# Block 0's gathers and sums placed inside the loop over expert groups

## The diff under test

The stage `experts` gets one slot per turn of its loop, and a new `experts_phase` sorts block 0's four gathers and four combines, and block 1's gathers, into these turns (the first two of block 1 inside the loop, the other two at its end). A gather now waits for the groups that can hold rows of its block and of those before it, `needed(s)`: 48 groups for block 0, 56 for block 1, all 104 for block 7; it reads only that part of `yg`. VectorE and ScalarE wait for all stores of the layer before attention, and GpSimd before it clears `kst1`. In the attention phases the combines of blocks 1 and 2, the projections of block 1, and in layer 1 the ffns of blocks 1 and 2, get other times.

```diff
--- before.py
+++ after.py
@@ -87,7 +87,7 @@
     if kind == "proj":
         return 2 * N_PROJ[stage[1]] + 6
     return {"weights": 1, "route": 19, "scatter": 4, "gather": 4, "combine": 4, "table": 3, "ffn": 17, "out": 5,
-            "attention": 2 * (PAIRS + DRAIN), "experts": 1}[kind]
+            "attention": 2 * (PAIRS + DRAIN), "experts": XGROUPS + 6}[kind]
 
 
 def at(stage, *when):
@@ -108,27 +108,46 @@
     return [(n,) + event for n, event in enumerate(events)]
 
 
+def needed(s):
+
+    return (EXPERTS + (s + 1) * TILES * TOPK) // XG
+
+
+def experts_phase(l):
+
+    timed = at(("experts", l), -1000, 1)
+    for n, turn in enumerate((62, 66, 70, 78)):
+        timed += [(turn - 1000, ("gather", l, 0), n)]
+    for n, turn in enumerate((68, 76, 84, 92)):
+        timed += [(turn - 1000, ("combine", l, 0), n)]
+    for n, turn in enumerate((86, 94, 115, 116)):
+        timed += [(turn - 1000, ("gather", l, 1), n)]
+    return timed
+
+
 def attention_phase(a):
 
     timed = at(("attention", a), 0, 0.5)
     for s in range(BLOCKS):
         w = BPAIRS * s
+        if s >= 2:
+            timed += at(("gather", a, s), *((w - 37.8, 3.5) if a == 0 else (w - 46.1, 3)))
+        if s == 1:
+            timed += at(("combine", a, s), *((-13.5, -10, -4, 5) if a == 0 else (-30, -26, -20, 8)))
         if a == 0:
-            first = {0: -60, 1: -28}.get(s, w - 37.8)
-            timed += at(("gather", a, s), first, 3.5)
-            timed += at(("combine", a, s), *((-56, 3) if s == 0 else (-2, 2.2) if s == 1 else (max(w - 34.3, 11 * s - 15.5), 3.4)))
-            timed += at(("proj", a, s), *((5, 6.2, 6.9, 7.3, 7.7, 0.46) if s == 1 else
+            if s >= 2:
+                timed += at(("combine", a, s), max(w - 34.3, 11 * s - 15.5), 3.4)
+            timed += at(("proj", a, s), *((3, 4.2, 4.9, 5.3, 5.7, 0.55) if s == 1 else
                                           (w - 15.2, w - 14, w - 13.2, w - 12.7, w - 12.2, 0.6)))
             timed += at(("out", a, s), w + 21.6, 0.5)
             timed += at(("route", 1, s), w + 24, w + 25.3, w + 26.2, 0.82)
             timed += at(("scatter", 1, s), w + 40.5, 3.5)
         else:
-            first = {0: -80, 1: -60}.get(s, w - 46.1)
-            timed += at(("gather", a, s), first, 3)
-            timed += at(("combine", a, s), *((-75, 3) if s == 0 else (-20, 3) if s == 1 else (w - 42.6, 3)))
-            timed += at(("ffn", 0, s), *((-7, -6.2, -5.45, 0.42) if s == 1 else
+            if s >= 2:
+                timed += at(("combine", a, s), *((-8, -3, 0, 3.5) if s == 2 else (w - 42.6, 3)))
+            timed += at(("ffn", 0, s), *((0.2, 1.2, 1.9, 0.33) if s == 1 else (7.2, 8.3, 9, 0.4) if s == 2 else
                                          (w - 32.4, w - 31.2, w - 30.45, 0.5)))
-            timed += at(("proj", a, s), *((0.9, 2, 2.8, 3.3, 3.8, 0.8) if s == 1 else
+            timed += at(("proj", a, s), *((8.2, 9.2, 9.7, 10.1, 10.5, 0.38) if s == 1 else
                                           (w - 15.2, w - 14, w - 13.2, w - 12.7, w - 12.2, 0.8)))
             timed += at(("out", a, s), w + 21.6, 0.4)
             timed += at(("ffn", 1, s), w + 23.3, w + 24.7, w + 25.55, 0.5)
@@ -189,8 +208,8 @@
 
 
 ORDER = Order()
-for part_ in (first_phase(), [(0, ("experts", 0), 0)], attention_phase(0), [(k, ("table", 1), k) for k in range(3)],
-              [(0, ("experts", 1), 0)], attention_phase(1)):
+for part_ in (first_phase(), experts_phase(0) + attention_phase(0), [(k, ("table", 1), k) for k in range(3)],
+              experts_phase(1) + attention_phase(1)):
     ORDER.run(part_)
 EVENTS, USE = ORDER.events, ORDER.use
 
@@ -398,6 +417,9 @@
             k, n = USE[stage]
             return k, n
 
+        def stores_of(k, groups):
+            return len([g for g in range(groups) if g % YST == k])
+
         def nth(kind, l, b):
             return l * BLOCKS + b
 
@@ -508,25 +530,30 @@
                 for t in range(TILES):
                     yield t
                     n = (l * BLOCKS + s) * TILES + t
-                    if s == 0 and t == 0:
+                    if t == 0:
                         for k in range(YST):
-                            done = len([g for g in range((l + 1) * XGROUPS) if g % YST == k])
-                            pool.wait_ge(y_stored[k], 16 * done)
-                        if l == 1:
-                            nc.gpsimd.memset(kst1, 0.0).then_inc(pads_ready, 1)
+                            pool.wait_ge(y_stored[k], 16 * stores_of(k, l * XGROUPS + needed(s)))
                     if n >= YBUF:
                         pool.wait_ge(combined, n - YBUF + 1)
                     for k in range(TOPK):
                         c = t * TOPK + k
-                        nc.gpsimd.indirect_dma_start(yk[:, n % YBUF, k, :], None, yg,
+                        nc.gpsimd.indirect_dma_start(yk[:, n % YBUF, k, :], None, yg[0:needed(s) * XG * P, :],
                                                      bass.IndirectOffsetOnAxis(idx_all[:, s, c:c + 1], 0)
                                                      ).then_inc(gathered[n % YBUF], 16)
 
+            def experts(l):
+                if l == 1:
+                    yield XGROUPS + 5
+
+                    for k in range(YST):
+                        pool.wait_ge(y_stored[k], 16 * stores_of(k, 2 * XGROUPS))
+                    nc.gpsimd.memset(kst1, 0.0).then_inc(pads_ready, 1)
+
             def idle(*_):
                 return iter(())
 
             program({"weights": idle, "route": idle, "scatter": scatter, "table": idle, "gather": gather, "combine": idle, "ffn": idle,
-                     "proj": idle, "out": idle, "attention": idle, "experts": idle})
+                     "proj": idle, "out": idle, "attention": idle, "experts": experts})
 
 
         @block.tensor
@@ -1033,6 +1060,9 @@
                         copy_y(i - 6)
                     if i < XGROUPS:
                         tanh(i)
+
+                for k in range(YST):
+                    act.wait_ge(y_stored[k], 16 * stores_of(k, (l + 1) * XGROUPS))
 
             def proj(a, s):
                 stage = ("proj", a, s)
@@ -1320,7 +1350,6 @@
                 nc.vector.tensor_scalar(etab[:, :], b_f[k][0:4, 0:P], float(P), None, ALU.mult).then_inc(fill_read[k], 1)
 
             def experts(l):
-                yield 0
 
                 def add_low_weights(i):
                     g = l * XGROUPS + i
@@ -1359,6 +1388,7 @@
                     nc.vector.tensor_copy(hT[:, g % 2, 1, :], e_hl[g % 2][:, :].bitcast(F16)[:, 0:XG * P]).then_inc(hTl_ready, 1)
 
                 for i in range(XGROUPS + 4):
+                    yield i
                     if i < XGROUPS:
                         add_low_weights(i)
                     if 0 <= i - 4 < XGROUPS:
@@ -1416,6 +1446,8 @@
                 ins.then_inc(fill_read[k], 1)
 
             def attention(a):
+                for k in range(YST):
+                    dve.wait_ge(y_stored[k], 16 * stores_of(k, (a + 1) * XGROUPS))
                 def maximum(p):
                     k = p // 2
                     keys = SEQ if a == 0 else W1KEYS
```

## The program it belongs to

```python
x = x + 0.5 * _L0_ffn_ref(_layernorm(x), ...)     # mixture of experts, layer 0
x = x + _L0_attn_ref(_layernorm(x), ...)          # attention 0
x = x + 0.5 * _L0_ffn_ref(_layernorm(x), ...)     # mixture of experts, layer 1, same weights
x = x + 0.5 * _L1_ffn_ref(_layernorm(x), ...)     # ffn 0
x = x + _L1_attn_ref(_layernorm(x), ...)          # attention 1 (windows of 32)
x = x + 0.5 * _L1_ffn_ref(_layernorm(x), ...)     # ffn 1

# inside _L0_ffn_ref
top_w, top_idx = jax.lax.top_k(probs, TOP_K)
h1 = jax.nn.silu(jnp.einsum('th,eih->eti', x, w_gate))
h1w = h1 * combine.T[:, :, None]
routed = jnp.einsum('eti,ehi->th', h1w, w_down)
```

## Baseline

| | us |
|---|---|
| median of 3 runs | 2608.77 (2602.56 to 2613.29) |
| the profiled execution, its time | 2606.46 |
| the profiled execution, its span | 2604.7 |
| TensorE busy | 1677.3 (64%) |
| VectorE busy | 1634.8 (63%) |
| ScalarE busy | 1231.3 (47%) |
| GpSimd busy | 1036.1 (40%) |

### Profiler output for the unedited kernel

One profiled execution on the slowest core, in us unless ns is written; L12 is line 12 of the kernel. 1 busy time (PEld: TensorE's weight loads), 2 busy tenths in 40 slices (PEclk: granted clock), 3 DMA queues, 4 the chain that ended last, 5 costly groups with the idle time before them and its releaser, 6 DMA issues.

```text
span 2604.7 us, 48336 instructions
## 1 busy us (share of the span) xinstructions
PE 1677.3 (64%) x16306; PEld 1065.8 (41%) x16306; DVE 1634.8 (63%) x5099; ACT 1231.3 (47%) x2217; POOL 1036.1 (40%) x1041
## 2 busy tenths in 40 slices
PE   1212115777189887887998237773448888888886
PEld 1111114555134444444554135552225555555554
DVE  5787856878345768668666748773445556555443
ACT  1211115888135544544554048883215556565554
POOL 4777771000666566666134620004664324420000
PEclk9655558999569888888998579997558889898898
DMA  9533219999211111111000169994111101100000
GB/s 376 218 114 127 87 48 175 222 210 216 73 43 45 36 42 44 47 46 45 15 27 33 45 136 218 216 213 125 43 47 31 26 24 33 33 19 6 6 6 9
DMA packets 381003, 229.46 MB, mean 88 GB/s; under 512 B 240736, under 2 KB 355552, under 8 KB 379104
## 3 DMA queue, kind: packets, MB, share of 16 engines
q1 hardware_dynamic: 348000, 159.19, 25.8%
q0 software_dynamic: 32768, 67.17, 8.8%
HBM read 54.29 MB, written 117.44 MB: 66 GB/s over the span
## 4 chain that ended last, share of the span: by engine, by line
PE 38%; DVE 24%; issue 16%; POOL 13%; ACT 7%; DMA 1%; DVEq 0%; SPq 0%; ACTq 0%; POOLq 0%
POOL xg L504 12%; PE bank L654 4%; PE bank L685 3%; DVE nmax L1426 3%; PE two_k L775 3%; PE bank L814 3%; DVE rarea L1284 3%; PE two_q L743 3%; PE two_k L627 2%; PE bank L892 2%; PE bank L904 2%; DVE arena L1359 2%; PE two_q L751 2%; PE two_k L787 2%; POOL yk L521 2%
## 5 line engine op out<-in xcount | busy, mean ns | idle before, releaser
L521 POOL DMA_INDIRECT yk<-yg,idx_all x512 | 491.9, 961 | 696.0 <-DVE xs_all L1392 282.6
L504 POOL DMA_INDIRECT xg<-rarea,idx_all x512 | 527.9, 1031 | 328.0 <-DVE idx_all L1277 174.6
L1426 DVE TENSOR_REDUCE nmax<-two_q 128x4 f32<-128x1024 f32 (+1 forms) x256 | 261.6, 1022 | 261.1 <-PE two_q L751 258.5
L1088 ACT ACTIVATE arena<-two_k 128x1024 f32<-128x1024 f32 (+1 forms) x256 | 220.9, 863 | 259.9 <-PE two_k L793 258.5
L1332 DVE TENSOR_REDUCE arena<-two_k 128x256 f32<-128x512 f32 x208 | 143.7, 691 | 166.8 <-PE two_k L629 166.5
L545 PE MATMUL bank<-con,xn 128*128 128x128 f32 x128 | 28.7, 365 | 314.5 <-ACT xn L964 258.5
L964 ACT ACTIVATE xn<-xs_all,ln 128x128 f32<-128x128 f32 x128 | 52.6, 482 | 282.7 <-DVE ln L1195 282.7
L627 PE MATMUL two_k<-wg,arena 128*128 x832 | 124.7, 231 | 76.7 <-DMA arena<-xg 75.1
L1284 DVE SCALAR_TENSOR_TENSOR rarea<-rarea,s 128x160 bf16<-128x160 f32 x512 | 166.5, 381 | 3.8
L654 PE MATMUL bank<-wd,arena 128*128 x1664 | 135.4, 222 | 49.7 <-DVE arena L1359 33.9
L775 PE MATMUL two_k<-con,alphaI 128*128 128x256 f16 x1024 | 155.4, 302 | 4.5 <-ACT arena L1088 4.5
(11 more groups left out here) (171 smaller groups left out, 4029.3 us busy)
## 6 DMA issues: line engine op xcount, KB each, us to landing
yg<-arena SPq DMA_DIRECT2D x208, 256.0 KB, 3.1
xg<-yk SPq DMA_DIRECT2D x52, 512.0 KB, 11.6
arena<-wdown SPq DMA_DIRECT2D x8, 1280.0 KB, 7.2
xg<-rarea,idx_all POOLq DMA_INDIRECT x512
yk<-yg,idx_all POOLq DMA_INDIRECT x512
arena<-wgate SPq DMA_DIRECT2D x4, 1280.0 KB, 15.0
arena<-xg SPq DMA_TRANSPOSE x208, 3.7
xs_all<-x SPq DMA_DIRECT2D x8, 256.0 KB, 8.6
```

Source lines behind the costliest of these rows:

```text
L504: nc.gpsimd.indirect_dma_start(xg, bass.IndirectOffsetOnAxis(idx_all[:, b, c:c + 1], 0), xrow[:, b % 2, t, :], None).then_inc(scattered[b ...
L521: nc.gpsimd.indirect_dma_start(yk[:, n % YBUF, k, :], None, yg, bass.IndirectOffsetOnAxis(idx_all[:, s, c:c + 1], 0)).then_inc(gathered[n ...
L1088: nc.scalar.activation(pbuf[:, i:i + 2, 0:COLS[a]], two_k[:, :, 0:COLS[a]], ACT.Exp).then_inc(exp_done, 1)
L1426: nc.vector.tensor_reduce(nmax[:, k % 2, c:c + 64].rearrange("p (j c) -> p j c", j=2)[:, :, 0:QT], two_q[:, :, :].rearrange("p j (t k) -> ...
```

## Expected

Two bubbles before attention, block 0's gathers and sums with TensorE mostly idle, were taken to bound the kernel where the change acts. Terms -44 - 53 - 43 + 20 + 20 = -100 us gave 2510 us, range 2478 to 2550.

## Measured

The edit saved 5.0% of the run time.

| | before | after |
|---|---|---|
| median, us | 2609.11 (2602.56 to 2613.29, 4 runs) | 2478.19 (2477.13 to 2483.06, 4 runs) |
| ratio | | 0.9504, 95% interval 0.9480 to 0.9528 |
| span of the profiled execution, us | 2604.7 | 2475.3 |

The change saves 130.9 us, or 5.0%. The profiled spans differ by 129.4 us. The two lines are the span and part 1 of the page after.

The account below looks back on a forecast made before the run.

Parts of the forecast that it names:

- Layer 0 loses the 44 us and keeps the projection's 36: Between layer 0's expert loop and attention: the idle 664 to 708 us goes, the 36 us projection before the first maximum stays.
- Layer 1 loses 53 us for block 0 and 43 for the order: Before attention 1: block 0's 53 us wait goes; of the following 83 us some 40 remain, giving 43 more.
- 20 us come back in attention 1: Work put off returns inside layer 1's attention, where TensorE is busiest: 14.2 us for the ffn, with sums and norms about 20.
- The loop pays 10 us per layer: In each layer's expert loop, the four added sums and the added gathers together cost 10 us.
- Sums and gathers mostly fill slack: In the expert loop, the reason for only 10 us per layer: VectorE is busy 156 of 195 us, and DMA keeps up.
- Attention 0 was taken as unchanged: Layer 0's attention: the forecast sum held no term for it.
- The way to lose, gathers landing behind their sum's turn: In the expert loop, full DMA queues delay gathers, in-order VectorE stops the loop: about 2635 us; chance of slower 0.04.
- The 15 us foretold per late sum: In the expert loop, the losing case's cost for each of eight sums, with 12 us of DMA time per layer.

## Afterwards

### Why the prediction was right in direction, and too small

The main cause of the gain is that block 0's rows are gathered and summed while the expert loop still runs, so that the stretch between the loop and attention loses its wait; in layer 1 the new order of blocks 1 and 2 shortens it a second time. From the last expert copy to the first maximum, layer 0 fell from 85.5 to 37.1 us and layer 1 from 164.0 to 61.2 us: 151.2 us of the two stretches, against 21.8 us given back net elsewhere. With only block 0's gathers and sums moved into the loop, and all other times as before, the kernel took 2520.76 us, 87 less; with only the new order of blocks 1 and 2, but the shorter wait of the gathers still in it, 2560.59, 47 less; the whole takes 131 off.

Point by point, against the forecast of -100 us (2510, range 2478 to 2550; measured 2478.19, 0.2 us inside the range):

- **Layer 0 loses the 44 us and keeps the projection's 36: right.** The stretch lost 48.4 us and kept 37.1. The 44 us were counted from the first gather, 664 us, and left out the wait for the last stores ahead of it. With only block 0's part placed in the loop it kept 37.1 us too. Whether block 1's early gathers help here is not shown, as 16 of them ran ahead into the loop of that kernel by themselves.
- **Layer 1 loses 53 us for block 0 and 43 for the order: right, 7 us too small.** It lost 102.8 us. Block 0's part alone took 49.3 off (164.0 to 114.7), and the rest of the change, block 1's early gathers and the new order, 53.5 more (114.7 to 61.2). The new order alone took 50.1 off (164.0 to 113.9).
- **20 us come back in attention 1: near in the total, in part by luck.** It is 23.4 us longer, but not evenly. The first 16 pairs took 97.9 us after and 67.4 before, because work put off, above all block 1's ffn, now shares them with the pairs (664 matmuls, 592 before). With block 0's part alone, where block 1's ffn stays ahead of the first pair, they took 68.4 us. So the work put off cost 30.5 us, half as much again as forecast. The other 112 pairs took 7.1 us less than before with the same matmuls, which the forecast did not have.
- **The loop pays 10 us per layer: the step that was mis-sized.** The loops were 8.4 and 1.3 us longer. Of the 8.4, 4.6 had accrued at the 61st group, before the first sum; in the five traced kernels without a sum so early, before among them, that part of the loop took 138.8 to 144.4 us in layer 0. What the sums add, with their gathers, is about 3.2 us per layer: in the stretch from the 68th to the 104th group, 91.3 us on average with four sums and 88.1 without. Four sums are 9.8 us of VectorE; the turns behind a sum run faster than usual (1.87 us for the next one, where the usual is 2.45, 88.1 us over 36) and win back two thirds.
- **"Sums and gathers mostly fill slack": right for four sums, and not for more.** With every sum done twice the stretch took 99.3 us, 8.0 more for another 9.8 us of work.
- **Attention 0 was taken as unchanged: the step that was missing.** It became 9.8 us shorter, 674.7 to 664.9. It goes with the new order, not with the early gathers: the four kernels with the new order took 664.9 to 667.8 us (667.8 with the order alone), and with block 0's part alone it was 676.4. Of the 9.8 us, 5.5 are there within 16 pairs. Before, three of block 1's sums of 2.45 us stood between the first six maxima (at 745, 752 and 759 us), and after only one (at 707.5). That is worth 2.7 us: 65.6 instead of 68.3 us with the order alone, and 65.6 also with the whole change and its sums moved early. The other 2.8 us, and the 4.2 behind the 16 pairs, go with a higher granted clock of TensorE (rows below).
- **The way to lose, gathers landing behind their sum's turn: it did not happen, but it would have been dear.** The last of the first tile's gathers was issued 17 us ahead of its sum (553.6 and 571.1 us), and no tile of block 0 had less. With the sums moved to turns 58 to 64 of the loop, ahead of their gathers, the loops took 17 and 21 us longer and the kernel 2521.89 us. The 15 us foretold per late sum were too much: four sums together waited 21.9 us in layer 0, since the next tile's gathers run on while VectorE waits.

The terms that were off make up the difference: 4.4 and 6.8 us in the two stretches, 10.3 in the loops, 9.8 in attention 0, less 3.4 in attention 1, and 1.5 in the rest, together 29.4 of the 129.4 us by which the profiled spans differ.

What stays open is the clock of TensorE in the attentions. The rows are start:end, length, busy us of PE, PEld, DVE, ACT, POOL, then granted clock, DMA share and GB/s. First the first 16 pairs of attention 0, before, with the sums early, and after, then its other 112 pairs before and after:

```profile
743.90:812.20 68.30, 61.00 (x486) 31.50 (x487) 40.02 (x105) 33.69 (x55) 45.13 (x48) 0.85 0.18 46
...
720.20:785.80 65.60, 60.52 (x486) 31.55 (x487) 34.92 (x87) 33.65 (x55) 29.02 (x31) 0.84 0.12 32
...
703.50:766.30 62.80, 56.45 (x486) 29.84 (x487) 34.91 (x86) 33.41 (x55) 28.97 (x31) 0.91 0.13 33
...
812.20:1418.60 606.40, 511.17 (x4239) 279.39 (x4240) 422.61 (x1434) 288.24 (x477) 334.48 (x345) 0.89 0.13 39
...
766.30:1368.50 602.20, 502.72 (x4239) 276.45 (x4240) 423.60 (x1435) 288.09 (x477) 337.84 (x346) 0.90 0.13 39
```

The same for the last 112 pairs of attention 1, before, after, with the sums done twice, and with the order alone:

```profile
2014.40:2557.30 542.90, 461.43 (x5033) 301.87 (x5033) 296.19 (x873) 316.50 (x586) 115.63 (x118) 0.89 0.07 19
...
1893.00:2428.80 535.80, 454.19 (x5034) 296.36 (x5034) 296.34 (x874) 317.05 (x587) 113.27 (x116) 0.90 0.07 19
...
1907.80:2449.40 541.60, 459.20 (x5034) 300.95 (x5034) 296.68 (x873) 317.19 (x587) 113.41 (x116) 0.89 0.07 18
...
1963.00:2511.00 548.00, 464.66 (x5033) 305.14 (x5033) 296.55 (x873) 316.61 (x587) 113.13 (x116) 0.88 0.07 18
```

Where the clock is higher, TensorE is busy a shorter time for the same matmuls, and the stretch is shorter. Kernels with the same program in attention differ in this: the first 16 pairs of attention 0 ran at 0.91 after and at 0.84 with the sums early, though the 37 us ahead of them were alike (TensorE busy 24.3 and 24.4 us), and the last 112 pairs of attention 1 at 0.90 (535.8 us) after and at 0.89 (541.6 us) with the sums done twice. The 548.0 us with the order alone go with 0.88. So some 14 us of the gain (2.8 and 4.2 in attention 0, 7.1 in attention 1) can't be put down to the change by these traces, one execution each, and what sets the clock was not tried.

### What to carry to other kernels

A stage that waits for all of the one before it is worth asking which part it needs: the first 48 of 104 groups were enough here, and the wait of 44 to 53 us went into a loop where it cost about 3. On in-order engines the place of the sums matters as much: behind their data the first four cost a third of their length and four more most of it, and ahead of it they stop the loop. Test such a change also with the shorter wait alone, for an engine with an empty queue runs ahead by itself, as GpSimd did for two tiles.

### What the runs showed of the hardware that was not expected

The DMA share, the mean busy share of the core's 16 DMA engines, stood above 1 in the loop, 1.07 before and 1.09 with the gathers in it (455 to 650 us), and yet GpSimd was busy hardly longer with a gather: a median of 947 ns in the loop of after and 944 ns in the empty gap of before. How soon a gather lands at such a share no run shows: block 0's sums in the loop of after, which waited for none, came 17 us or more behind their last gather. With the sums early VectorE did wait for the landing, but the loop stopped with it, and the share fell:

```profile
540.00:584.00 44.00, 18.21 (x196) 15.20 (x196) 21.84 (x60) 14.09 (x29) 33.24 (x35) 0.65 0.71 149
```

There tile 0's eighth gather began at 549.19 us and its sum at 552.05, 2.86 us later, where before, with the DMA share at 0.20, it was 673.10 to 675.68, 2.58 us. The two gathers in question, one after the other, first with the sums early:

```profile
549.19 0.95 POOL L540 DMA_INDIRECT yk<-yg,idx_all  x1 [0.30 <-issue]
```

and before:

```profile
673.10 0.94 POOL L521 DMA_INDIRECT yk<-yg,idx_all  x1 [0.30 <-issue]
```

Over block 0's eight tiles in both layers it was 2.59 to 3.87 us with the sums early, 3.08 on average, and 2.57 to 2.73 before, 2.63 on average. The Trainium skill, "DMA: Bandwidth & Descriptors", section "SWDGE vs HWDGE vs iDMA", says that DMAs issued by GpSimd and those issued by SyncE feed different queues inside each DMA engine, which takes turns between them. The 0.45 us more on average beside SyncE's transposes and stores fit this, but no run here shows the queues.
